# First attention of a four-layer network: four of sixteen query heads' products moved from VectorE to GpSimd

## The chip, the cores and the metric

The kernel runs on one core of a Trainium2 chip. The metric is the time of one execution on the device in microseconds (us); lower is better. The engines are called as the profile calls them: PE is TensorE (PEld its weight loads), DVE is VectorE, ACT is ScalarE, POOL is GpSimd, SP is the engine that issues the DMAs here.

## What is computed

The whole network applies four layers one after another to `x` of shape (32, 128, 144): a rotation built from a matrix exponential (L0), and three transformer layers (L1 to L3). The change touches only the attention of L1, called "attention 0" here. For each of 32 samples and each of 128 tokens, it lets the 16 *heads of the same token* attend to each other (not token to token):

```python
        scale = DH ** (-0.5)                       # DH = 144 / 16 = 9, H = 16
        qkv = x @ qkv_w + qkv_b
        qkv = qkv.reshape(n, t, 3, H, DH)
        q, k, v = (qkv[:, :, 0], qkv[:, :, 1], qkv[:, :, 2])
        attn = jnp.einsum('nthd,ntkd->nthk', q * scale, k)
        attn = jax.nn.softmax(attn, axis=-1)
        out = jnp.einsum('nthk,ntkd->nthd', attn, v)
        out = out.transpose(0, 2, 1, 3).reshape(n, t, d)
        return out @ proj_w + proj_b
```

So every token has its own 16 by 16 score matrix over a depth of 9: 16 x 16 x 9 = 2304 products for the scores and as many for the weighted values.

## The kernel before

Each layer is a stage with its own block of five programs, one for each engine, held together by semaphores. In attention 0 the tokens lie on the 128 partitions and everything of one token lies along the free axis. A step `b` of the stage's loop belongs to a sample; each engine's program calls `step(b, u)` for b from -2 to 35 (`u = b % 2`), with the middle as a hardware loop of two steps. Tiles with a dimension of 2 alternate by `u` (or `w = 1 - u`). One sample passes through the steps as a pipeline; no scheduler is involved, the order on each engine is the order in which the code is written:

- DVE normalises sample b+2 (`hn`, L924); PE turns it and multiplies it with the qkv weights (L828, L829, L856, L857); ACT copies q and k to `qk` (L885) and v to `vv` (L889). This happens in step b for sample b+2.
- DVE forms all 2304 products of q and k of sample b+1 in one instruction (`qk_prod`, L934), sums them over the depth of 9 (`score`, L941), and takes the maximum per head (`top`, L944). `qk_prod` is a single buffer.
- In step b, DVE subtracts the maximum from the scores of sample b (L938, between L934 and L941), ACT takes the exponential and writes it into `pv_prod` (L874).
- The exponentials are then multiplied with the values. POOL does this for keys 0 to 11 of sample b (`weigh`, which the profile shows at L807, 1728 elements), and DVE for keys 12 to 15 one step later (also L807, 576 elements).
- PE sums the 16 keys by multiplying with the identity (L843), DVE forms the reciprocal of the softmax sum and the output (L948, L952), SP sends it through a buffer in DRAM to turn heads and tokens (L913, L915), PE and DVE do the projection and add it to `x` (L850, L956, L927). DVE prepares the next layer's statistics (L960, L963, and in every other step L966 and L967), and POOL raises the variances of two samples to the power -1/2 (L902).

The part of DVE's step in its written order: L924 (`hn`), L927 (add to x), L807 (its 4 keys), L934 (products), L938 (subtract), L941 (reduce), L944 (maximum), L948, L952, L956, L960, L963. POOL's step: L807 (12 keys), and in odd steps L902.

```python
POOL_KEYS = H - 4
pool.wait_ge(S["v_copied"], b + 1)
pool.wait_ge(S["exp_done"], b + 1)
weigh(nc.gpsimd, u, slice(0, POOL_KEYS)).then_inc(S["pv_done"], 1)
```

Of the kernel before, what the change touches and what calls it, by code (L numbers as in the profile page):

```python
# [25 lines left out]
ALU = mybir.AluOpType  # L26
AX = mybir.AxisListType

P = 128
# [4 lines left out]
H = 16  # L34
DH = D // H
# [26 lines left out]
def program(nc, t):  # L62
    ctx = ExitStack()
    with ctx:
# [3 lines left out]
        def sem(name):  # L68
            return ctx.enter_context(nc.semaphore(name))
# [49 lines left out]
        with adapter:  # L119
# [12 lines left out]
            with ExitStack() as c:  # L132
                def tsb(name, shape, dt=F32):
                    return c.enter_context(nc.sbuf_tensor(name, shape, dt))
# [639 lines left out]
        with ExitStack() as c:  # L774
            def tsb(name, shape, dt=F32):
# [6 lines left out]
            qk = tsb("h_qk", [P, 2, 2 * D])  # L782
            vv = tsb("h_v", [P, 2, D])
            qk_prod = tsb("h_qk_prod", [P, H, H, DH])
# [2 lines left out]
            rsum = tsb("h_rsum", [P, H])  # L787
            pv_prod = tsb("h_pv_prod", [P, 2, H, H, DH + 1])
            POOL_KEYS = H - 4
            out_h = tsb("h_out", [P, 2, D])  # L790
            y = tsb("h_y", [P, 2, D])
            at0 = tsb("h_at0", [P, 2, T])
            at1 = tsb("h_at1", [P, 2, T])
            upd = tsb("h_upd", [P, 2, D])
            names = ("set hn_done ht_mm ht_done qkv_mm qk_copied v_copied qk_done score_done max_done sub_done exp_done rsum_done pv_done pv_rest "
                     "pvsum_mm out_done turn_out turn_in y_mm y_done proj_mm upd_done x_new stat_done aggr_done var_new rstd_new").split()
            S = {k: sem("h_" + k) for k in names}
            b_tp, b_mm, b_ty, b_pj = bank[0:4]
# [2 lines left out]
            def has(b, ahead):  # L801

                return not isinstance(b, int) or 0 <= b + ahead < B

            def weigh(eng, u, k):
                n = k.stop - k.start
                return eng.tensor_tensor(pv_prod[:, u, k, :, 0:DH], pv_prod[:, u, k, :, DH].unsqueeze(3).to_broadcast([P, n, H, DH]),  # L807
                                         vv[:, u, k.start * DH:k.stop * DH].rearrange("p (k d) -> p k d", d=DH).unsqueeze(2).to_broadcast([P, n, H, DH]), ALU.mult)

            def drive(eng, step):  # L810
                for b in range(-2, 4):
                    step(b, b % 2)
                with eng.Fori(0, (B - 6) // 2) as i:
                    step(i * 2 + 4, 0)
                    step(i * 2 + 5, 1)
                for b in range(B - 2, B + 4):
                    step(b, b % 2)

            with nc.Block() as block:
                @block.tensor  # L820
                def _(pe):
                    def step(b, u):
                        w = 1 - u
                        if has(b, 2):
                            pe.wait_ge(S["hn_done"], b + 3)
                            if has(b, 1):
                                pe.wait_ge(S["ht_done"], b * 2 + 4)
                            nc.tensor.transpose(b_tp[:, 0:T], hn[:, u, 0:P], ident[:, :])  # L828
                            nc.tensor.transpose(b_tp[0:DT, T:2 * T], hn[:, u, P:D], ident[:, :]).then_inc(S["ht_mm"], 1)  # L829
# [6 lines left out]
                        if has(b, -1):  # L836
# [3 lines left out]
                            for k in range(H):  # L840
                                if k == POOL_KEYS:
                                    pe.wait_ge(S["pv_rest"], b)
# [19 lines left out]
                @block.scalar  # L862
                def _(act):
                    def step(b, u):
                        w = 1 - u
                        if has(b, -3):
                            act.wait_ge(S["y_mm"], b - 2)
                            nc.scalar.copy(at0[:, w, :], b_ty[:, 0:T]).then_inc(S["y_done"], 1)
                            nc.scalar.copy(at1[0:DT, w, :], b_ty[0:DT, T:2 * T]).then_inc(S["y_done"], 1)
                        if has(b, 0):  # L870
                            if has(b, -2):
                                act.wait_ge(S["pvsum_mm"], b - 1)
                            act.wait_ge(S["sub_done"], b + 1)
                            nc.scalar.activation(pv_prod[:, u, :, :, DH].rearrange("p k h -> p h k"), score[:, u, :, :], ACT.Exp, scale=SM).then_inc(S["exp_done"], 1)  # L874
                        if has(b, 2):
                            act.wait_ge(S["ht_mm"], b + 3)
                            if has(b, 1):
                                act.wait_ge(S["qkv_mm"], b + 2)
                            nc.scalar.activation(ht0[:, u, :], b_tp[:, 0:T], ACT.Identity, bias=mod[:, 0, 0, bass.ds(b + 2, 1)], scale=mod[:, 0, 1, bass.ds(b + 2, 1)]).then_inc(S["ht_done"], 1)
                            nc.scalar.activation(ht1[0:DT, u, :], b_tp[0:DT, T:2 * T], ACT.Identity, bias=modt[0:DT, 0, 0, bass.ds(b + 2, 1)], scale=modt[0:DT, 0, 1, bass.ds(b + 2, 1)]).then_inc(S["ht_done"], 1)  # L880
                        if has(b, 2):
                            act.wait_ge(S["qkv_mm"], b + 3)
                            if has(b, 0):
                                act.wait_ge(S["qk_done"], b + 1)
                            nc.scalar.copy(qk[:, u, :], b_mm[:, 0:2 * D]).then_inc(S["qk_copied"], 1)  # L885
                            if has(b, 0):
                                act.wait_ge(S["pv_done"], b + 1)
                                act.wait_ge(S["pv_rest"], b + 1)
                            nc.scalar.copy(vv[:, u, :], b_mm[:, 2 * D:3 * D]).then_inc(S["v_copied"], 1)  # L889

                    drive(nc.scalar, step)

                @block.gpsimd
                def _(pool):
                    def step(b, u):
                        if has(b, 0):
                            pool.wait_ge(S["v_copied"], b + 1)
                            pool.wait_ge(S["exp_done"], b + 1)
                            weigh(nc.gpsimd, u, slice(0, POOL_KEYS)).then_inc(S["pv_done"], 1)
                        if has(b, -4) and u:  # L900
                            pool.wait_ge(S["var_new"], b - 3)
                            nc.gpsimd.tensor_tensor(rstd_all[:, bass.ds(b - 5, 2)], var_all[:, bass.ds(b - 5, 2)], mhalf[:, :].to_broadcast([P, 2]), ALU.pow).then_inc(S["rstd_new"], 2)  # L902

                    drive(nc.gpsimd, step)
                    pool.wait_ge(S["rstd_new"], B)
# [14 lines left out]
                def _(dve):  # L920
                    def step(b, u):
                        w = 1 - u
# [5 lines left out]
                        if has(b, -1):  # L928
                            dve.wait_ge(S["exp_done"], b)
                            weigh(nc.vector, w, slice(POOL_KEYS, H)).then_inc(S["pv_rest"], 1)  # L930
                        if has(b, 1):
                            dve.wait_ge(S["qk_copied"], b + 2)
                            heads = qk[:, w, :].rearrange("p (s h d) -> p s h d", s=2, d=DH)
                            nc.vector.tensor_tensor(qk_prod[:, :, :, :], heads[:, 0].unsqueeze(2).to_broadcast([P, H, H, DH]),  # L934
                                                    heads[:, 1].unsqueeze(1).to_broadcast([P, H, H, DH]), ALU.mult).then_inc(S["qk_done"], 1)
                        if has(b, 0):
                            dve.wait_ge(S["max_done"], b + 1)
                            nc.vector.tensor_tensor(score[:, u, :, :], score[:, u, :, :], top[:, :].unsqueeze(2).to_broadcast([P, H, H]), ALU.subtract).then_inc(S["sub_done"], 1)  # L938
                        if has(b, 1):
                            dve.wait_ge(S["qk_done"], b + 2)  # L940
                            nc.vector.tensor_reduce(score[:, w, :, :], qk_prod[:, :, :, :], AX.X, ALU.add).then_inc(S["score_done"], 1)  # L941
                        if has(b, 1):
                            dve.wait_ge(S["score_done"], b + 2)
# [26 lines left out]
                    nc.vector.memset(at1[:, :, :], 1.0).then_inc(S["set"], 1)  # L970
                    dve.wait_ge(S["set"], 2)
                    drive(nc.vector, step)
                    dve.wait_ge(S["var_new"], B)


        names = ("hn_done ht_mm ht_done qkv_mm qkv_done square_done ssum_done rq_done qkn_done high_done va_done rest_done "
                 "midp_done low_done hi_done lo_done qs_mm qs_done ks_mm ks_done s_mm max_done neg_done q2_mm q2_done st_mm exp_done "
                 "pv_mm ot_done back_mm rsum_done at_done at_mm at_ev proj_mm upd_done x_new stat_done aggr_done var_new rstd_new ms_done set_done ng_mm ng_done ln_done newt_done").split()
        S = {k: sem("a_" + k) for k in names}
# [400 lines left out]
        names = "set hn_done h_mm h_done hi_done lo_done fc1_mm gelu_done fc2_mm upd_done x_new ".split()  # L1380
# [664 lines left out]
```

## Time and profile before

| | |
|---|---|
| median of 3 runs | 1643.5 us (1642.75 to 1643.67) |
| the profiled execution | 1642.23 us, its span 1640.4 us |
| DVE busy over the span | 1119.8 us (68%) |
| POOL busy over the span | 651.2 us (40%) |
| PE busy over the span | 1370.2 us (84%) |
| attention 0 | about 186 to 478 us of the span |

The span is the profiled stretch from the first to the last instruction; the execution's own time is 1.8 us longer. Busy shares over the whole span mix stages with different limits, so the rows further down are taken from the stage of attention 0.

### The profile page before, as it was taken

What the parts mean: (1) busy time and instruction counts of PE and PEld (TensorE: products, weight loads), DVE (VectorE), ACT (ScalarE), POOL (GpSimd) and SP (SyncE); (2) the same over time, 40 slices, a digit from 0 to 9 for tenths busy, and PEclk for the clock granted to TensorE, in tenths of its full rate; (3) what the DMA queues carried; (4) which work ended last, traced back from release to release, by engine and by line L of the source; (5) the groups of instructions that cost most, each with busy time, mean ns of one, the idle gap of its engine ahead of it and who ended that gap; (6) DMA issues with size and microseconds to landing.
All of it is one profiled execution on the core that took longest, in us unless ns stands there. A gap on an engine that the chain in (4) does not pass through costs nothing. (4 is left out here: it accounts for less than half of the span.)

```text
span 1640.4 us, 37835 instructions
## 1 busy us (share of the span) xinstructions
PE 1370.2 (84%) x13177; PEld 1077.3 (66%) x13177; DVE 1119.8 (68%) x3181; ACT 768.6 (47%) x1751; POOL 651.2 (40%) x1001
## 2 busy tenths in 40 slices
PE   6797688778857956888886795799998799999998
PEld 3675367667646844666665684577776588887777
DVE  5786799999956855998986675588887633233222
ACT  2364122222213316988895231698987333333331
POOL 0255244444432316777773231344453322222220
PEclk9988899998988975999999798699999799999999
DMA  3701111111111000000000100100000000000000
GB/s 118 242 2 56 65 16 17 16 18 16 16 34 41 0 32 28 2 1 0 0 2 2 58 0 13 47 2 0 0 1 3 1 8 8 1 6 8 8 8 15
DMA packets 88367, 37.37 MB, mean 23 GB/s; under 512 B 71215, under 2 KB 84595, under 8 KB 87223
## 3 DMA queue, kind: packets, MB, share of 16 engines
q1 hardware_dynamic: 87334, 33.51, 7.9%
q10 hardware_dynamic: 930, 2.50, 0.4%
q8 instruction: 63, 1.03, 0.3%
q14 instruction: 40, 0.33, 0.1%
HBM read 30.65 MB, written 5.35 MB: 22 GB/s over the span
## 5 line engine op out<-in xcount | busy, mean ns | idle before, releaser
L1316 DVE TENSOR_REDUCE a_rmax<-bank 128x8 f32<-128x1024 f32 x128 | 156.5, 1223 | 27.6 <-PE bank L1090 24.6
L807 POOL TENSOR_TENSOR h_pv_prod<-h_pv_prod,h_v 128x1728 f32<-128x1728 f32 x32 | 111.4, 3480 | 158.1 <-ACT h_pv_prod L874 158.1
L843 PE MATMUL bank<-h_pv_prod,ident 128*128 128x160 f32 x1024 | 151.6, 308 | 2.4 <-POOL h_pv_prod L807 2.4
L843 PEld LDWEIGHTS bank<-h_pv_prod,ident 128*128 128x128 f32 x1024 | 146.6, 197 | 4.4 <-DVE h_out L952 1.8
L1797 PE MATMUL bank<-w_main,m_hid 128*128 128x144 f32 x1024 | 146.8, 298 | 0.0
L1843 ACT ACTIVATE m_hid<-bank 128x512 f32<-128x512 f32 x144 | 85.5, 598 | 124.7 <-PE bank L1782 124.6
L1196 ACT ACTIVATE a_pt<-bank 128x512 f32<-128x512 f32 x256 | 136.5, 582 | 7.3 <-PE bank L1101 6.2
L1797 PEld LDWEIGHTS bank<-w_main,m_hid 128*128 128x128 f32 x1024 | 132.9, 195 | 9.7 <-issue 0.8
L1903 DVE SCALAR_TENSOR_TENSOR m_upd<-bank,m_wts,m_upd 128x144 f32<-128x144 f32 x96 | 30.8, 363 | 133.4 <-PE bank L1797 133.4
L1545 ACT ACTIVATE m_hid<-bank 128x512 f32<-128x512 f32 (+1 forms) x80 | 47.7, 597 | 110.6 <-PE bank L1458 110.5
L1297 POOL TENSOR_TENSOR a_stack<-a_rest,a_stack 128x144 bf16<-128x144 f32 x128 | 57.3, 471 | 95.9 <-ACT a_stack L1247 95.9
L1858 POOL TENSOR_TENSOR m_lo<-m_h,m_hi 128x512 fp32r<-128x512 f32 x8 | 10.1, 1265 | 195.2 <-ACT m_hi L1846 195.2
L934 DVE TENSOR_TENSOR h_qk_prod<-h_qk 128x2304 f32<-128x2304 f32 x32 | 81.7, 2552 | 5.2 <-ACT h_qk L885 5.2
L1468 PE MATMUL bank<-w_main,m_hid 128*128 128x144 f32 x512 | 74.9, 289 | 10.9 <-ACT m_hid L1545 10.9
L941 DVE TENSOR_REDUCE h_score<-h_qk_prod 128x256 f32<-128x2304 f32 x32 | 81.5, 2546 | 0.0
L1098 PE MATMUL bank<-a_qs,a_ks 54*128 54x128 bf16 x1024 | 75.5, 221 | 6.5 <-ACT a_pt L1196 6.3
L1468 PEld LDWEIGHTS bank<-w_main,m_hid 128*128 128x128 f32 x512 | 66.8, 189 | 18.6 <-ACT m_hid L1545 18.6
L1122 PE MATMUL bank<-a_pt,a_va 128*32 128x128 f32 x2048 | 69.2, 276 | 6.6 <-ACT a_pt L1196 6.6
L1101 PE MATMUL bank<-a_neg_t,a_pick 64*128 64x128 bf16 x1024 | 74.7, 219 | 0.0
L1564 POOL TENSOR_TENSOR m_lo<-m_h,m_hi 128x512 fp32r<-128x512 f32 x16 | 20.2, 1265 | 132.9 <-ACT m_hi L1527 132.9
L1236 ACT COPY a_ks<-bank 128x1024 bf16<-128x1024 bf16 x64 | 64.3, 1004 | 17.3 <-PE bank L1130 17.3
L1779 PE MATMUL bank<-m_hi,w_hi 128*128 128x512 f32 x144 | 62.5, 434 | 4.3 <-ACT m_hid L1843 4.3
(390 smaller groups left out, 3878.4 us busy)
## 6 DMA issues: line engine op xcount, KB each, us to landing
gate_all<-gates_dram SPq DMA_DIRECT2D x6, 2304.0 KB, 8.5
x_all<-in_x SPq DMA_DIRECT2D x1, 2304.0 KB, 9.6
turned<-h_out SPq DMA_DIRECT2D x32, 72.0 KB, 5.4
h_y<-turned SPq DMA_DIRECT2D x32, 72.0 KB, 1.9
out<-x_all SPq DMA_DIRECT2D x8, 288.0 KB, 2.5
gate_all<-in_skew SPq DMA_DIRECT2D x1, 2048.0 KB
x_all<-in_ada SPq DMA_DIRECT2D x1, 1296.0 KB
w_main<-in_main ACTq DMA_DIRECT2D x1, 1226.0 KB
```

The costliest lines, as they stand in the source:

```text
L807: return eng.tensor_tensor(pv_prod[:, u, k, :, 0:DH], pv_prod[:, u, k, :, DH].unsqueeze(3).to_broadcast([P, n, H, DH]), vv[:, u, k.start * ...
L843: mm = nc.tensor.matmul(b_sum[w][:, 0:H * (DH + 1)], ident[:, :], pv_prod[:, w, k, :, :].rearrange("p h d -> p (h d)"), start=(k == 0), st ...
L934: nc.vector.tensor_tensor(qk_prod[:, :, :, :], heads[:, 0].unsqueeze(2).to_broadcast([P, H, H, DH]), heads[:, 1].unsqueeze(1).to_broadcast ...
L941: nc.vector.tensor_reduce(score[:, w, :, :], qk_prod[:, :, :, :], AX.X, ALU.add).then_inc(S["score_done"], 1)
L1098: nc.tensor.matmul(b_st[e][:, (h % 8) // 2 * T:((h % 8) // 2 + 1) * T], ks[r, p, h // 2, :], qs[r, p, h // 2, :], start=True, stop=False)
L1101: mm = nc.tensor.matmul(b_st[e][:, (h % 8) // 2 * T:((h % 8) // 2 + 1) * T], pick[r, h + e, :], neg_t[r, w, :], start=False, stop=True)
L1122: mm = nc.tensor.matmul(b_ov[r:r + 32, h // 4 * T:(h // 4 + 1) * T], va[:, (v + D_) % 4, h, :], pt[:, u, h, :], start=True, stop=True)
L1196: nc.scalar.activation(pt[:, w, 8 * half + c:8 * half + 8:2, :], b_st[c][:, :].rearrange("p (h t) -> p h t", t=T), ACT.Exp, scale=SM).then ...
L1316: nc.vector.tensor_reduce(rmax[:, 8 * half:8 * half + 8].rearrange("p (j c) -> p c j", c=2), s_pair, AX.X, ALU.max).then_inc(S["max_done"], 1)
L1468: mm = nc.tensor.matmul(b_fc2[s // 2][:, (s % 2) * D:(s % 2 + 1) * D], hid[0:k, e % 2 if experts > 1 else u, m, s * T:(s + 1) * T], wt, st ...
L1797: mm = nc.tensor.matmul(dst[e], hid[:, p, e * (MT - 1) + m, s * T:(s + 1) * T], w_main[l][:, o:o + D], start=False, stop=m == MT - 2)
L1843: nc.scalar.activation(hid[:, p, j, :], b_fc1[(p * TILES + i) % 2][:, :], ACT.Gelu_apprx_tanh).then_inc(S["gelu_done"], 1)
```

## The change

`qk_prod` is split by query head. A helper `meet` forms the products of a slice of query heads with all 16 keys. DVE calls it for heads 0 to 11 (1728 elements in place of 2304), POOL for heads 12 to 15 (576 elements) at the beginning of its step, ahead of its 12 keys of the values. POOL's part waits for the copy of q and k, and for the reduction of the sample before it (`score_done`), since `qk_prod` is a single buffer; it signals `qk_rest`. DVE's reduction and ACT's next copy of q and k wait for `qk_rest` in addition to `qk_done`. No other stage is touched.

```diff
+            DVE_HEADS = H - 4
...
+            def meet(eng, u, q):
+
+                n = q.stop - q.start
+                heads = qk[:, u, :].rearrange("p (s h d) -> p s h d", s=2, d=DH)
+                return eng.tensor_tensor(qk_prod[:, q, :, :], heads[:, 0, q].unsqueeze(2).to_broadcast([P, n, H, DH]),
+                                         heads[:, 1].unsqueeze(1).to_broadcast([P, n, H, DH]), ALU.mult)
...
                             if has(b, 0):
                                 act.wait_ge(S["qk_done"], b + 1)
+                                act.wait_ge(S["qk_rest"], b + 1)
                             nc.scalar.copy(qk[:, u, :], b_mm[:, 0:2 * D]).then_inc(S["qk_copied"], 1)
...
                     def step(b, u):
+                        if has(b, 1):
+                            pool.wait_ge(S["qk_copied"], b + 2)
+                            if has(b, 0):
+                                pool.wait_ge(S["score_done"], b + 1)
+                            meet(nc.gpsimd, 1 - u, slice(DVE_HEADS, H)).then_inc(S["qk_rest"], 1)
                         if has(b, 0):
                             pool.wait_ge(S["v_copied"], b + 1)
...
                         if has(b, 1):
                             dve.wait_ge(S["qk_copied"], b + 2)
-                            heads = qk[:, w, :].rearrange("p (s h d) -> p s h d", s=2, d=DH)
-                            nc.vector.tensor_tensor(qk_prod[:, :, :, :], heads[:, 0].unsqueeze(2).to_broadcast([P, H, H, DH]),
-                                                    heads[:, 1].unsqueeze(1).to_broadcast([P, H, H, DH]), ALU.mult).then_inc(S["qk_done"], 1)
+                            meet(nc.vector, w, slice(0, DVE_HEADS)).then_inc(S["qk_done"], 1)
...
                         if has(b, 1):
                             dve.wait_ge(S["qk_done"], b + 2)
+                            dve.wait_ge(S["qk_rest"], b + 2)
                             nc.vector.tensor_reduce(score[:, w, :, :], qk_prod[:, :, :, :], AX.X, ALU.add).then_inc(S["score_done"], 1)
```

POOL's program in the hardware loop of attention 0, two steps long, stands before as follows; `h_pv_prod` is the tile of the weighted values, and the ISA and REGISTER_ALU rows are waits and counters.

```order
L813 ISA
L807 TENSOR_TENSOR h_pv_prod<-h_pv_prod,h_v 128x192x9
L897 REGISTER_ALU
L807 TENSOR_TENSOR h_pv_prod<-h_pv_prod,h_v 128x192x9
L901 REGISTER_ALU
L902 ISA
L902 TENSOR_TENSOR rstd_all<-var_all,mhalf 128x2
L813 REGISTER_ALU
```

With the change the same loop reads as follows; L810 is the line of `meet` and `h_qk_prod` the tile of products of q and k, L815 the line of `weigh`, L916 the power.

```order
L821 ISA
L908 REGISTER_ALU
L810 TENSOR_TENSOR h_qk_prod<-h_qk 128x576
L815 TENSOR_TENSOR h_pv_prod<-h_pv_prod,h_v 128x192x9
L906 REGISTER_ALU
L810 TENSOR_TENSOR h_qk_prod<-h_qk 128x576
L815 TENSOR_TENSOR h_pv_prod<-h_pv_prod,h_v 128x192x9
L915 REGISTER_ALU
L916 ISA
L916 TENSOR_TENSOR rstd_all<-var_all,mhalf 128x2
```

Each POOL step has one instruction more, which stands directly behind the 12 keys of the step before (in every other step behind the power).

DVE's program in the first step of the same loop, from the normalisation to the maximum, stands before as follows.

```order
L924 TENSOR_SCALAR h_hn<-x_all,mean_all,rstd_all 128x144
L926 REGISTER_ALU
L927 ISA
L927 TENSOR_TENSOR x_all<-x_all,h_upd 128x144
L929 REGISTER_ALU
L807 TENSOR_TENSOR h_pv_prod<-h_pv_prod,h_v 128x64x9
L934 TENSOR_TENSOR h_qk_prod<-h_qk 128x2304
L937 REGISTER_ALU
L938 TENSOR_TENSOR h_score<-h_score,h_top 128x256
L941 TENSOR_REDUCE h_score<-h_qk_prod 128x256
L944 TENSOR_REDUCE h_top<-h_score 128x16
```

With the change it is the following.

```order
L938 TENSOR_SCALAR h_hn<-x_all,mean_all,rstd_all 128x144
L940 REGISTER_ALU
L941 ISA
L941 TENSOR_TENSOR x_all<-x_all,h_upd 128x144
L943 REGISTER_ALU
L815 TENSOR_TENSOR h_pv_prod<-h_pv_prod,h_v 128x64x9
L810 TENSOR_TENSOR h_qk_prod<-h_qk 128x1728
L949 REGISTER_ALU
L950 TENSOR_TENSOR h_score<-h_score,h_top 128x256
L954 TENSOR_REDUCE h_score<-h_qk_prod 128x256
L957 TENSOR_REDUCE h_top<-h_score 128x16
```

Nothing is moved on DVE: the products (L810) have 1728 elements in place of 2304, at the same place, and the reduction (L954) still reads all of them.

## Rows read from the trace of the kernel before

**Rows 1.** The page's first line.

```profile
span 1640.4 us, 37835 instructions
```

**Rows 2.** Windows: stretch, busy us and instructions of PE, PEld, DVE, ACT, POOL; clock, DMA.

```profile
186.00:478.00 292.00, 234.34 (x1401) 193.97 (x1402) 262.28 (x403) 71.58 (x222) 121.71 (x46) 0.95 0.15 16
300.00:340.00 40.00, 33.12 (x213) 28.15 (x212) 37.88 (x56) 10.67 (x34) 17.24 (x7) 1.00 0.14 17
```

**Rows 3.** Timeline, one step: start us, duration us, engine, line, operation, [idle before].

```profile
336.81 0.42 DVE L938 TENSOR_TENSOR h_score<-h_score,h_top 128x256 f32<-128x256 f32 x1
337.15 2.54 DVE L941 TENSOR_REDUCE h_score<-h_qk_prod 128x256 f32<-128x2304 f32 x1
...
338.07 3.48 POOL L807 TENSOR_TENSOR h_pv_prod<-h_pv_prod,h_v 128x1728 f32<-128x1728 f32 x1 [4.35 <-ACT h_pv_prod L874]
...
340.69 0.40 ACT L885 COPY h_qk<-bank 128x288 f32<-128x288 f32 x1 [2.21 <-PE bank L857]
...
341.51 0.35 DVE L924 TENSOR_SCALAR h_hn<-x_all,mean_all,rstd_all 128x144 f32 x1
...
342.00 0.75 DVE L807 TENSOR_TENSOR h_pv_prod<-h_pv_prod,h_v 128x576 f32<-128x576 f32 x1
...
342.49 4.53 PE L843 MATMUL bank<-h_pv_prod,ident 128*128 128x160 f32 x32
342.67 2.55 DVE L934 TENSOR_TENSOR h_qk_prod<-h_qk 128x2304 f32<-128x2304 f32 x1
...
345.13 0.42 DVE L938 TENSOR_TENSOR h_score<-h_score,h_top 128x256 f32<-128x256 f32 x1
...
348.39 0.25 DVE L948 RECIPROCAL h_rsum<-bank 128x16 f32<-128x16 f32 x1
```

**Rows 4.** Timeline, the next step, which follows POOL's power.

```profile
350.38 0.70 POOL L902 TENSOR_TENSOR rstd_all<-var_all,mhalf 128x2 f32 x1 [0.44 <-DVE var_all L967]
350.56 0.35 DVE L924 TENSOR_SCALAR h_hn<-x_all,mean_all,rstd_all 128x144 f32 x1 [0.36 <-issue]
...
351.04 0.75 DVE L807 TENSOR_TENSOR h_pv_prod<-h_pv_prod,h_v 128x576 f32<-128x576 f32 x1
...
351.71 2.55 DVE L934 TENSOR_TENSOR h_qk_prod<-h_qk 128x2304 f32<-128x2304 f32 x1
...
354.18 0.42 DVE L938 TENSOR_TENSOR h_score<-h_score,h_top 128x256 f32<-128x256 f32 x1
```

**Rows 5.** Lines L934, L807 and L843: duration ns min/median/max, first and last start.

```profile
L934 DVE TENSOR_TENSOR h_qk_prod<-h_qk x32: 2544/2553/2559, 191.9 to 456.4; 128x2304 f32<-128x2304 f32 x32
L807 POOL TENSOR_TENSOR h_pv_prod<-h_pv_prod,h_v x32: 3462/3480/3497, 201.4 to 465.7; 128x1728 f32<-128x1728 f32 x32
L843 PE MATMUL bank<-h_pv_prod,ident x1024: 299/299/604, 205.5 to 474.9; 128*128 128x160 f32 x171
```

**Rows 6.** Timeline, start of attention 0: a POOL instruction and a DVE instruction in it.

```profile
201.43 3.47 POOL L807 TENSOR_TENSOR h_pv_prod<-h_pv_prod,h_v 128x1728 f32<-128x1728 f32 x1 [16.50 <-ACT h_pv_prod L874]
...
203.43 1.56 DVE L924 TENSOR_SCALAR h_hn<-x_all,mean_all,rstd_all 128x144 f32<-128x144 f32 x1
```

**Rows 7.** Timeline, end of attention 0: a DVE instruction and POOL's power.

```profile
470.42 0.75 DVE L807 TENSOR_TENSOR h_pv_prod<-h_pv_prod,h_v 128x576 f32<-128x576 f32 x1
470.44 1.29 POOL L902 TENSOR_TENSOR rstd_all<-var_all,mhalf 128x2 f32<-128x2 f32 x1 [1.21 <-DVE var_all L967]
```

**Rows 8.** Timeline, two stretches of layer 3's experts: POOL among DVE instructions.

```profile
1290.94 0.34 DVE L1930 TENSOR_SCALAR m_hn<-x_all,mean_all,rstd_all 128x128 f32<-128x128 f32 x1
1291.05 1.37 POOL L1861 TENSOR_TENSOR m_hi<-m_h,m_hi 64x512 fp32r<-64x512 f32 x1
1291.20 1.27 DVE L1930 TENSOR_SCALAR m_hn_st<-x_all,mean_all,rstd_all 128x64 f32<-128x64 f32 x1
...
1297.66 1.49 POOL L1871 TENSOR_TENSOR m_bias<-m_bias,m_term 128x576 f32<-128x576 f32 x1
1297.67 1.57 DVE L1930 TENSOR_SCALAR m_hn<-x_all,mean_all,rstd_all 128x128 f32<-128x128 f32 x1
```

**Rows 9.** Lines L1868 and L1871 on POOL: duration ns min/median/max.

```profile
L1868 POOL TENSOR_TENSOR m_term<-b,m_wts x24: 1152/1154/1157, 1296.4 to 1581.7; 128x576 f32<-128x576 f32 x24
L1871 POOL TENSOR_TENSOR m_bias<-m_bias,m_term x24: 1397/1402/1544, 1297.7 to 1582.9; 128x576 f32<-128x576 f32 x24
```

More of the change, by code:

```diff
@@ L794, in program @@
             upd = tsb("h_upd", [P, 2, D])
-            names = ("set hn_done ht_mm ht_done qkv_mm qk_copied v_copied qk_done score_done max_done sub_done exp_done rsum_done pv_done pv_rest "
+            names = ("set hn_done ht_mm ht_done qkv_mm qk_copied v_copied qk_done qk_rest score_done max_done sub_done exp_done rsum_done pv_done pv_rest "
                      "pvsum_mm out_done turn_out turn_in y_mm y_done proj_mm upd_done x_new stat_done aggr_done var_new rstd_new").split()
```

## The prediction, made before the changed kernel ran

> **What bounds the kernel now.** The change lies in one stage, so I read the windows first, to see which engine fills that stage. Attention 0 takes 292 of 1640.4 us, and DVE is busy in 262 of them [rows 1, 2]. In the middle DVE has 37.88 us of 40, against 33.12 for PE and 17.24 for POOL [rows 2]. So POOL looks like an engine with room, and DVE is the engine to relieve.
>
> Then the timeline of one step, to see whether DVE's order alone sets the pace. From one L938 (336.81) to the next (345.13) are 8.32 us; to the one after (354.18) 9.05, because that step also makes means and variances and closes the loop [rows 3, 4]. DVE is never short of input: PE's sum L843 ends at 347.02, and the reciprocal that needs it starts at 348.39 because DVE comes to it only then, which is 1.37 us of slack [rows 3]. q and k are copied by 341.09, and their products start at 342.67 [rows 3]. So what is taken off DVE comes off the step, and what is added to DVE's chain is added to it, 32 times [rows 5].
>
> The third thing to read is where POOL works. Its 12 keys run from 338.07 to 341.55 [rows 3]. In that stretch DVE reduces (one input in SBUF) or reads PSUM. The instructions of DVE that read two SBUF tensors (L927, L807, L934, L938) all lie outside it, from 341.78 on. That layout matters, as the next part shows.
>
> **What comes off.** DVE's products shrink from 2304 to 1728 elements. 2304 take 2.553 us [rows 5], and DVE's other product of the same kind, 576 elements, takes 0.75 [rows 3]: 1.80 us for 1728 elements more, or 1.04 ns for one. 576 fewer save 0.60 us a step. All of it would come off the step: 32 x 0.60 = 19.2 us.
>
> **What is added on POOL.** 576 products of two SBUF operands. The new form is not in the trace. The nearest rows are POOL's own 576-element instructions: 1.154 us where an operand is one value a partition for each row, 1.402 for two full operands [rows 9]. A third of the weighing would be 1.16 [rows 5], but that one spreads each exponential over 9 elements, while the new one reads 9 different values of both operands. So I take 1.40, with 1.15 as the lower bound. POOL itself has the time: 3.48 + 1.40 is far under 8.32.
>
> **Where it lands.** POOL's program is in order. The new product of step b stands behind the 12 keys of step b-1, which end at 341.55; both of its waits are long met by then (copy at 341.09, reduction at 339.69) [rows 3]. So it starts at about 341.6, just when DVE begins L924, L927, L807 and L934. In the other kind of step it stands behind the power, which ends at 351.08, in the middle of DVE's L807 [rows 4]. It can't come earlier in either, and DVE's reduction now waits for it.
>
> **What happens when the two meet.** Three places of the trace show it. POOL's 12 keys run from 201.43 to 204.90; DVE's L924, begun inside them at 203.43, takes 1.56 us in place of 0.35 and ends at 204.99 [rows 3, 6]. In reverse, DVE's L807 runs at 470.42, and POOL's power begun 0.02 us later takes 1.29 us in place of 0.70, while L807 keeps its 0.75 [rows 4, 7]. That L807 is a product of two SBUF tensors, the kind that the new one meets. And with a queue on both sides, POOL gets in between: L1930 runs 0.34 us, POOL's instruction begun inside it comes next, and DVE's following one lasts 1.27 us and ends 0.05 us after POOL's [rows 8]. So one engine stands still while the other works, and the work of both adds up.
>
> The Trainium skill says this as a rule, in "SBUF — State Buffer", section "Who interferes with whom": a DVE instruction with two SBUF inputs and a GpSimd instruction that reads SBUF exclude each other for the length of the whole instruction, and the second one to issue waits. The trace agrees in the three places above. By that rule POOL's room is no room in the part of the step where this product lands.
>
> **The price of the meeting.** How much DVE loses is read off the same rows. Against a POOL instruction of 1.49 us, DVE's L1930 takes 1.57 in place of 0.34, a loss of 1.23, which is 0.26 less than POOL's duration; against one of 1.37 us it loses at least 1.27 - 0.34 = 0.93, 0.44 less [rows 8]; L924 behind the 12 keys ends 0.09 after POOL and needs 0.35, so it gets going about 0.26 before POOL's recorded end [rows 3, 6]. The start and end of a POOL instruction thus overlap with DVE by about a quarter of a microsecond. DVE's loss is then 1.40 - 0.25 = 1.15 us, once a step, whichever of L927, L807, L934 or L938 is the one held.
>
> **The sum.** A step changes by 1.15 - 0.60 = +0.55 us, and 32 of them by +17.6 us. The added waits (DVE's and ACT's on the new semaphore) I cost at nothing: POOL's product ends before L934 or inside the step, some two microseconds ahead of the reduction; if that cover is gone, it is the second rival below. ACT's copy of q and k waits for a product that is long done. PE is delayed with DVE's L924 in the one kind of step by up to 1.15 us, DVE by 0.55 behind it, so of the slack of 1.37 us some 0.8 is left. The profiled execution took 1642.2 us (its span 1640.4); 1642.2 + 17.6 = 1659.8. The median of the runs shown is 1.3 us above the profiled execution, so I say **1661 us**.
>
> Its own bounds: with the cheapest POOL product and the smallest loss seen, 1.15 - 0.26 = 0.89, the step grows by 0.29 and the kernel by 9 us, 1653. With 1.40 and nothing overlapped, plus some 0.1 us for getting in and out, the loss is 1.50, the step grows by 0.90, and the kernel by 29 us, 1672.
>
> **Rivals.**
>
> First, the whole POOL instruction is lost (1.40 a step, net +0.80, +26 us, 1669). The rows above speak for 0.26 less, but all of them are with short DVE instructions whose own beginning may hide under POOL's end; with a 1.95 us product that may be another amount. It is inside the bounds just given. The rule of the skill named above, taken literally, gives this number.
>
> Second, DVE keeps the port: its four instructions follow each other without a gap, POOL waits through all of them, and starts only after L938, so that the reduction waits about 1.3 us for the new semaphore. Then everything after shifts, POOL's 12 keys end earlier against DVE's next L924, and the next product of POOL runs partly beside L956 to L963, which read PSUM or one tensor. That step loses only about 0.45. Mean loss 0.88, net +0.28, +9 us, 1652. Against it: in rows 8 POOL came in between two DVE instructions at the first chance.
>
> Third, the other side: the two products do not exclude each other, since what is seen with L1930 and L924 are short one-tensor instructions, and the power in rows 7 is a single case. Then the step falls by 0.60, POOL's product ends before DVE's of 1.95 us, and the kernel takes 1643.5 - 19.2 = 1624. It decides at a loss of 0.60 us a step: under that the change gains. For it speaks only that the exact pair is in no row; against it L807 in rows 7, a product of two SBUF tensors like L934.
>
> Fourth, the sums on PE become the bound. L843 takes 4.53 us at a granted clock of 1.00 and single ones have taken twice their median (604 against 299 ns) [rows 3, 5]. At half the clock the sum would take 9.06 us, 4.5 more than now against about 0.8 us left, so some 3.7 us for each step in which the clock is low. Five such steps more than before would be +18 us on top, about 1680. The stage's mean clock is 0.95 now [rows 2], and a longer step lowers PE's share of it only from 33.1 us of 40 to about 31.
>
> **How the numbers follow.** The forecast with its bounds, the first rival included, 0.78 (0.12 of it the first rival); the second rival 0.07; the third 0.07; the fourth 0.04; and 0.04 that POOL's product proves so cheap or so well placed that loss and saving cancel. A measurement of this kernel can tell about 0.2%, 3.3 us, from no change. Slower is then 0.78 + 0.07 + 0.04 = 0.89, no change 0.04, faster 0.07. The range from 1651 to 1673 holds the forecast's bounds and the second rival.
>
> **What the profile after would show.** DVE's products (L810) at about 1.95 us where nothing holds them; DVE idle nowhere more than before, but one of L924, L927, L807 (now L815) or L934 (now L810) in each step about 1.15 us longer than now, ending within 0.1 us of POOL's L810. POOL's L810 at 1.40 us, or more where it waits for a DVE instruction to finish. L938 to L938 (now L950) at 8.9 and 9.6 us in place of 8.32 and 9.05. The stage some 18 us longer and all later stages as before. The prediction is wrong if POOL's L810 overlaps with DVE's L810 and both keep their lengths (third rival), if DVE's reduction waits for POOL (second), or if the reciprocal waits for PE (fourth).

## The result, and the profile after

The changed kernel takes 1664.1 us (median of 4 runs, 1660.8 to 1665.2) against 1643.6 for the kernel before on the same chip. The ratio is 1.0123, with a 95% interval from 1.0105 to 1.0140: slower by 1.2%, or 20.5 us. The forecast was 1661, slower. The profiled execution took 1663.2 us, its span is 1661.3, 20.9 more than before.

The page's first lines show the busy time of the engines over the span.

```profile
span 1661.3 us, 37930 instructions
## 1 busy us (share of the span) xinstructions
PE 1378.9 (83%) x13177; PEld 1084.1 (65%) x13177; DVE 1137.1 (68%) x3181; ACT 768.4 (46%) x1751; POOL 704.4 (42%) x1033
```

DVE was to be relieved of 32 x 0.60 us, and is busy for 17 us *more* than the 1119.8 of before. That is the first thing to see: a held instruction counts as busy. POOL has 32 instructions and 53 us more.

Next the durations of the instructions that the change touches (ns min/median/max, first and last start).

```profile
L810 DVE TENSOR_TENSOR h_qk_prod<-h_qk x32: 1943/1947/3099, 191.3 to 476.6; 128x1728 f32<-128x1728 f32 x32
L810 POOL TENSOR_TENSOR h_qk_prod<-h_qk x32: 1315/1343/3106, 191.3 to 476.5; 128x576 f32<-128x576 f32 x32
L938 DVE TENSOR_SCALAR h_hn<-x_all,mean_all,rstd_all x32: 350/1099/1551, 185.5 to 465.6; 128x144 f32 x26, 128x144 f32<-128x144 f32 x6
```

The saving is there: DVE's product has a median of 1.947 us against 2.553 [rows 5]. But the normalisation, untouched by the change, has a median of 1.10 us where [rows 3] had 0.35, and the longest product takes 3.10. The timeline of two steps says why (start us, duration us; only DVE's and POOL's rows up to the subtraction are kept).

```profile
343.33 0.70 POOL L916 TENSOR_TENSOR rstd_all<-var_all,mhalf 128x2 f32 x1 [0.44 <-DVE var_all L980]
343.50 0.35 DVE L938 TENSOR_SCALAR h_hn<-x_all,mean_all,rstd_all 128x144 f32 x1 [0.36 <-issue]
343.77 0.30 DVE L941 TENSOR_TENSOR x_all<-x_all,h_upd 128x144 f32 x1
343.99 0.75 DVE L815 TENSOR_TENSOR h_pv_prod<-h_pv_prod,h_v 128x576 f32<-128x576 f32 x1
344.00 1.94 POOL L810 TENSOR_TENSOR h_qk_prod<-h_qk 128x576 f32<-128x576 f32 x1
344.66 3.10 DVE L810 TENSOR_TENSOR h_qk_prod<-h_qk 128x1728 f32<-128x1728 f32 x1
...
347.68 0.41 DVE L950 TENSOR_TENSOR h_score<-h_score,h_top 128x256 f32<-128x256 f32 x1
...
352.36 1.32 POOL L810 TENSOR_TENSOR h_qk_prod<-h_qk 128x576 f32<-128x576 f32 x1
352.37 1.41 DVE L938 TENSOR_SCALAR h_hn<-x_all,mean_all,rstd_all 128x144 f32 x1
353.70 0.30 DVE L941 TENSOR_TENSOR x_all<-x_all,h_upd 128x144 f32 x1
353.92 0.75 DVE L815 TENSOR_TENSOR h_pv_prod<-h_pv_prod,h_v 128x576 f32<-128x576 f32 x1
354.59 1.94 DVE L810 TENSOR_TENSOR h_qk_prod<-h_qk 128x1728 f32<-128x1728 f32 x1
...
356.46 0.41 DVE L950 TENSOR_TENSOR h_score<-h_score,h_top 128x256 f32<-128x256 f32 x1
```

In the first of the two steps, behind the power, POOL's product begins 0.01 us after DVE's L815, is held by it (1.94 us in place of 1.32), and then holds DVE's own product (3.10 in place of 1.95), which ends 1.82 us after POOL's. In the next step POOL's product gets in 0.01 us ahead of the normalisation, which takes 1.41 in place of 0.35 and ends 0.10 after it. The loss is 1.15 us in the one kind of step and 1.06 in the other. From L950 to L950 are 8.78 us across the held normalisation and 9.58 across the power and the held product, where no wait is added; before, they were 8.32 and 9.05 [rows 3, 4]. That is +0.46 and +0.53, or 15.8 us in 16 steps of each kind.

The rest is in the waits. This is DVE's wait for PE's sums in steps from 230 to 457 us (us in total, times, longest).

```profile
DVE h_rsum L961 <- PE bank L851: 5.2, 6, 0.9
```

With a seventh behind 457 us, DVE waits 0.86 us for PE in seven steps, and such a step takes 10.56 us in place of 9.58. Before, DVE waited four times in this stretch, 0.35 us at most, and these four steps took 8.64 to 8.78 us in place of 8.32, 1.6 us more in all. One of the seven in PE's timeline:

```profile
353.92 0.33 PE L836 MATMUL bank<-ident,h_hn 128*128 128x128 f32 x1 [2.75 <-DVE h_hn L938]
...
354.41 6.21 PE L851 MATMUL bank<-h_pv_prod,ident 128*128 128x160 f32 x32
...
363.35 0.32 PE L836 MATMUL bank<-ident,h_hn 128*128 128x128 f32 x1 [0.79 <-DVE h_hn L938]
...
363.84 4.53 PE L851 MATMUL bank<-h_pv_prod,ident 128*128 128x160 f32 x32
```

And the granted clock in windows of 2 us of the same stretch (after the five engines' busy times: clock, DMA share, GB/s).

```profile
352.00:354.00 2.00, 0.08 (x1) 0.09 (x2) 1.83 (x5) 0.00 (x0) 1.68 (x2) 1.00 0.47 33
354.00:356.00 2.00, 2.00 (x12) 1.90 (x13) 2.00 (x2) 0.58 (x3) 0.00 (x0) 0.73 0.07 4
356.00:358.00 2.00, 2.00 (x10) 2.00 (x9) 2.00 (x3) 1.03 (x3) 0.23 (x1) 0.50 0.00 0
```

In the steps with the held normalisation PE is idle for 2.75 us where it was idle for 1.35; in the steps with the power its pause shrank, from 2.09 us to 1.49 or less. In the step shown the clock is granted at 0.50 (1.2 of 2.4 GHz) behind the long pause, the sums take 6.21 us in place of 4.53, and DVE waits. Not every such pause is followed by this: of the thirteen of 2.73 to 2.77 us between 236 and 470 us, seven are followed by sums of 5.90 to 6.22 us, six by sums of 4.53 to 4.56. Before, four of twelve pauses of 2.09 us were followed by sums of 5.73 to 6.24 us. They cost little, since the sums then ended 1.36 us before DVE came for them; behind the held normalisation it is 0.76.

### The profile page after: what moved, and what is told of

Its sections match the earlier page's. It is cut to its first block and busy times, and to the rows that moved or that the text cites. A ratio compares the mean times of both kernels' runs of the same rounds, so it can differ in the third digit from the quotient of the medians.

```text
span 1661.3 us, 37930 instructions
## 1 busy us (share of the span) xinstructions
PE 1378.9 (83%) x13177; PEld 1084.1 (65%) x13177; DVE 1137.1 (68%) x3181; ACT 768.4 (46%) x1751; POOL 704.4 (42%) x1033
## 5 line engine op out<-in xcount | busy, mean ns | idle before, releaser
L851 PE MATMUL bank<-h_pv_prod,ident 128*128 128x160 f32 x1024 | 159.4, 318 | 2.0 <-POOL h_pv_prod L815 2.0
L815 POOL TENSOR_TENSOR h_pv_prod<-h_pv_prod,h_v 128x1728 f32<-128x1728 f32 x32 | 111.3, 3477 | 109.8 <-ACT h_pv_prod L882 109.8
L851 PEld LDWEIGHTS bank<-h_pv_prod,ident 128*128 128x128 f32 x1024 | 154.4, 206 | 3.8 <-DVE h_out L965 2.3
L1871 POOL TENSOR_TENSOR m_lo<-m_h,m_hi 128x512 fp32r<-128x512 f32 x8 | 10.1, 1268 | 195.7 <-ACT m_hi L1859 195.7
L954 DVE TENSOR_REDUCE h_score<-h_qk_prod 128x256 f32<-128x2304 f32 x32 | 81.3, 2540 | 1.3 <-POOL h_qk_prod L810 1.3
L810 DVE TENSOR_TENSOR h_qk_prod<-h_qk 128x1728 f32<-128x1728 f32 x32 | 77.2, 2412 | 5.2 <-ACT h_qk L894 5.2
L1481 PEld LDWEIGHTS bank<-w_main,m_hid 128*128 128x128 f32 x512 | 66.8, 189 | 18.6 <-ACT m_hid L1558 18.6
```

Of the source, the lines that this page charges most:

```text
L810: return eng.tensor_tensor(qk_prod[:, q, :, :], heads[:, 0, q].unsqueeze(2).to_broadcast([P, n, H, DH]), heads[:, 1].unsqueeze(1).to_broad ...
L851: mm = nc.tensor.matmul(b_sum[w][:, 0:H * (DH + 1)], ident[:, :], pv_prod[:, w, k, :, :].rearrange("p h d -> p (h d)"), start=(k == 0), st ...
L1481: mm = nc.tensor.matmul(b_fc2[s // 2][:, (s % 2) * D:(s % 2 + 1) * D], hid[0:k, e % 2 if experts > 1 else u, m, s * T:(s + 1) * T], wt, st ...
```

## The experiments

Each kernel was timed in turn with the kernel before on one chip; ratios are to that, with their 95% intervals. The kernel before took 1642.9 us in the first group (e1 to e4), 1643.5 in the second (e5, e6, e7, e9) and 1640.5 beside e8.

**e1, the loss alone.**

```diff
-                            meet(nc.gpsimd, 1 - u, slice(DVE_HEADS, H)).then_inc(S["qk_rest"], 1)
+                            meet(nc.gpsimd, 1 - u, slice(DVE_HEADS, H), spare[:, :, :, :]).then_inc(S["qk_rest"], 1)
...
-                            meet(nc.vector, w, slice(0, DVE_HEADS)).then_inc(S["qk_done"], 1)
+                            meet(nc.vector, w, slice(0, H)).then_inc(S["qk_done"], 1)
```

> POOL makes its 576 products as in the changed kernel, with the same waits and signals, but into a tile of its own that nobody reads, and DVE makes all 2304 itself. Theory (the two engines exclude each other at SBUF): the loss stands alone, 1.1 us in each of 32 steps, +35 us, about 1679 us; one DVE instruction a step is about 1.1 us longer. PE's slack stays at 1.37 minus 1.1, so few waits for PE. Rival (nothing excludes; the changed kernel lost by the added wait of the reduction and by PE starting late): POOL's product costs nothing beside DVE, 1643 to 1650 us.

Measured: 1680.0 us, ratio 1.0223 (1.0201 to 1.0245), +37 us. POOL's product, of use to nobody and far from filling POOL, costs 37 us. Behind the power it reads as follows.

```profile
353.31 0.75 DVE L816 TENSOR_TENSOR h_pv_prod<-h_pv_prod,h_v 128x576 f32<-128x576 f32 x1
353.32 1.93 POOL L811 TENSOR_TENSOR h_spare<-h_qk 128x576 f32<-128x576 f32 x1
353.98 3.69 DVE L811 TENSOR_TENSOR h_qk_prod<-h_qk 128x2304 f32<-128x2304 f32 x1
```

DVE's product of 2304 elements takes 3.69 in place of 2.55: the loss is 1.14, the same as for 1728 elements. It goes by POOL's instruction, not by DVE's. POOL writes into a tile of its own here, so the loss isn't one of the shared tile either.

**e2, a POOL instruction that only writes.**

```diff
-                            meet(nc.gpsimd, 1 - u, slice(DVE_HEADS, H)).then_inc(S["qk_rest"], 1)
+                            nc.gpsimd.tensor_tensor(tiny[:, :], mhalf[:, 0:1], mhalf[:, 0:1], ALU.mult)
+                            nc.gpsimd.memset(spare[:, :], 0.0).then_inc(S["qk_rest"], 1)
...
-                            meet(nc.vector, w, slice(0, DVE_HEADS)).then_inc(S["qk_done"], 1)
+                            meet(nc.vector, w, slice(0, H)).then_inc(S["qk_done"], 1)
```

> As the run before it, but in place of POOL's product stands a multiplication of one element and then a memset of 1536 elements (about 1.3 us), which reads nothing in SBUF. Theory in its narrow form (a DVE product of two SBUF tensors is held only by a POOL instruction that reads): in the steps behind POOL's power, where the product meets L815 and L810, nothing is held; the other steps depend on whether the normalisation L938 is held by a write. 1644 to 1662 us. Theory in its wide form (any POOL instruction holds DVE): as the run before, about 1679 us. Rival (nothing excludes): 1643 to 1646 us with L938 at 0.35 us everywhere.

Measured: 1661.6 us, ratio 1.0110 (1.0093 to 1.0128). The two kinds of steps come apart:

```profile
346.71 2.55 DVE L812 TENSOR_TENSOR h_qk_prod<-h_qk 128x2304 f32<-128x2304 f32 x1
346.78 1.38 POOL L912 MEMSET h_spare<- 128x1536 f32 x1
...
353.86 0.21 POOL L911 TENSOR_TENSOR h_tiny<-mhalf 128x1 f32<-128x1 f32 x1
353.87 1.60 DVE L941 TENSOR_SCALAR h_hn<-x_all,mean_all,rstd_all 128x144 f32 x1
353.99 1.40 POOL L912 MEMSET h_spare<- 128x1536 f32 x1
```

The memset lies wholly inside DVE's product of two SBUF tensors, and both keep their lengths. In another step the product begins 0.60 us after a memset (226.81 and 226.21 us) and keeps its 2.54 us too, so it isn't held in either order. The normalisation, with one SBUF tensor and two scalars, begins beside the one-element product and is held until the memset's end (1.60 us against 0.35). So of the POOL instructions tried the product is held only by those that read, the normalisation also by one that writes.

Thirteen steps of the stage have this held normalisation. That costs 1.2 us in each of twelve and 1.5 in one, 15.8 us. Seven steps are 0.35 to 0.44 us longer by waits of DVE for PE, 2.8 us, and the 1.6 us of such waits in the kernel before fall away. Together these are 17.0 us in the profiled stage; the medians of the runs differ by 18.6.

**e3, the saving alone.**

```diff
-                            nc.vector.tensor_tensor(qk_prod[:, :, :, :], heads[:, 0].unsqueeze(2).to_broadcast([P, H, H, DH]),
-                                                    heads[:, 1].unsqueeze(1).to_broadcast([P, H, H, DH]), ALU.mult).then_inc(S["qk_done"], 1)
+                            nc.vector.tensor_tensor(qk_prod[:, 0:DVE_HEADS, :, :], heads[:, 0, 0:DVE_HEADS].unsqueeze(2).to_broadcast([P, DVE_HEADS, H, DH]),
+                                                    heads[:, 1].unsqueeze(1).to_broadcast([P, DVE_HEADS, H, DH]), ALU.mult).then_inc(S["qk_done"], 1)
```

> The kernel before with DVE's product cut to 12 heads and nothing on POOL; the products of the last four heads are left out (they are zero). The saving stands alone: 32 x 0.60 = 19.2 us less, 1624 us, if PE keeps its slack of 1.37 - 0.60 = 0.77 us; if PE's clock falls in some steps, up to 6 us of it are lost, 1630.

Measured: 1623.8 us, ratio 0.9884 (0.9867 to 0.9900), -19.1 us. Nothing of the saving is lost to PE. Saving and loss add up: +37.1 - 19.1 = +18.0, against +20.5 for the change; the 2.5 us between them lie within the intervals of the three ratios.

**e4, POOL's product behind DVE's share of the weighing.**

```diff
+                            if has(b, -1):
+                                pool.wait_ge(S["pv_rest"], b)
                             meet(nc.gpsimd, 1 - u, slice(DVE_HEADS, H)).then_inc(S["qk_rest"], 1)
```

> The changed kernel, with POOL's product waiting in addition for DVE's own share of the weighing (L815) of the same step. Theory: nothing holds the normalisation any more, so PE starts in time, and the 0.87 us waits of DVE for PE vanish (about -6 us); but DVE's product L810 has the port first, POOL waits behind it, and the subtraction L950 or the reduction is late by 1.1 to 1.3 us instead. About 1658 us (1654 to 1663). Rival (the loss was the late start of PE alone): 1624 to 1645 us.

Measured: 1660.7 us, ratio 1.0111 (1.0094 to 1.0128). Its timeline:

```profile
353.85 1.95 DVE L810 TENSOR_TENSOR h_qk_prod<-h_qk 128x1728 f32<-128x1728 f32 x1
354.10 2.89 POOL L810 TENSOR_TENSOR h_qk_prod<-h_qk 128x576 f32<-128x576 f32 x1 [1.37 <-DVE h_pv_prod L815]
355.71 1.56 DVE L952 TENSOR_TENSOR h_score<-h_score,h_top 128x256 f32<-128x256 f32 x1
```

Now DVE's product is first, POOL's is held by it (2.89 us in place of 1.32), and then holds the subtraction (1.56 in place of 0.42): a loss of 1.14 again, at another place. That the late start of PE was the whole loss is refuted. The profiled span is 3.1 us shorter than the changed kernel's, but the two ratios (1.0111 and 1.0123) are not clear of each other. In nine steps DVE's subtraction goes ahead of POOL's waiting product, and the reduction waits for that product instead:

```profile
316.97 3.23 POOL L810 TENSOR_TENSOR h_qk_prod<-h_qk 128x576 f32<-128x576 f32 x1 [1.37 <-DVE h_pv_prod L815]
...
318.59 0.42 DVE L952 TENSOR_TENSOR h_score<-h_score,h_top 128x256 f32<-128x256 f32 x1
...
320.31 2.55 DVE L956 TENSOR_REDUCE h_score<-h_qk_prod 128x256 f32<-128x2304 f32 x1 [1.30 <-POOL h_qk_prod L810]
```

So POOL does not always get in at the first chance. These waits, eight of them between 230 and 457 us, take the place of the held subtraction, and such a step is 0.25 us longer than one with the hold (9.11 us against 8.86, 9.84 against 9.59).

From 230 to 457 us DVE never waits for PE. But the slow sums are still there: eight of the twelve pauses of PE above 2.4 us are followed by sums of 5.45 to 6.21 us. One of them:

```profile
325.90 0.33 PE L836 MATMUL bank<-ident,h_hn 128*128 128x128 f32 x1 [2.88 <-DVE h_hn L940]
...
326.53 6.04 PE L851 MATMUL bank<-h_pv_prod,ident 128*128 128x160 f32 x32
```

They cost nothing since DVE's loss now lies behind the normalisation: at full clock the sums end 1.9 us or more before DVE comes for them, against 0.76 behind the held normalisation.

**e5, the same gate, and DVE reads q from PSUM.** ACT makes a second copy of q into one of two PSUM banks (`bank` in the profile) that this stage did not use, so DVE's product has one input in SBUF.

```diff
+            b_q = bank[6:8]
...
-                return eng.tensor_tensor(qk_prod[:, q, :, :], heads[:, 0, q].unsqueeze(2).to_broadcast([P, n, H, DH]),
+                mine = heads[:, 0] if eng is nc.gpsimd else b_q[u][:, 0:D].rearrange("p (h d) -> p h d", d=DH)
+                return eng.tensor_tensor(qk_prod[:, q, :, :], mine[:, q].unsqueeze(2).to_broadcast([P, n, H, DH]),
...
                             nc.scalar.copy(qk[:, u, :], b_mm[:, 0:2 * D]).then_inc(S["qk_copied"], 1)
+                            nc.scalar.copy(b_q[u][:, 0:D], b_mm[:, 0:D]).then_inc(S["q_copied"], 1)
...
+                            if has(b, -1):
+                                pool.wait_ge(S["pv_rest"], b)
...
                             dve.wait_ge(S["qk_copied"], b + 2)
+                            dve.wait_ge(S["q_copied"], b + 2)
```

> The gated kernel of the run e4, and DVE's product reads q from a PSUM bank (ACT copies q there as well; k still comes from SBUF), so that it has one input in SBUF. Theory (only DVE instructions with two SBUF inputs, or the normalisation, exclude a POOL instruction that reads): POOL's 1.32 us lie wholly beside DVE's 1.95, nothing is held, the step falls by 0.60 less some 0.07 for PSUM, 1624 to 1629 us, faster than the kernel before. Rival (POOL and DVE exclude each other whatever DVE reads): as e4, about 1661.

Measured: 1625.8 us, ratio 0.9894 (0.9878 to 0.9911): faster than the kernel before by 17 us, and 35 us faster than e4, from which it differs only in where DVE reads q and in ACT's copy that puts it there.

```profile
349.08 1.95 DVE L812 TENSOR_TENSOR h_qk_prod<-bank,h_qk 128x1728 f32<-128x1728 f32 x1
...
349.33 1.34 POOL L812 TENSOR_TENSOR h_qk_prod<-h_qk 128x576 f32<-128x576 f32 x1 [1.36 <-DVE h_pv_prod L817]
...
350.95 0.41 DVE L956 TENSOR_TENSOR h_score<-h_score,h_top 128x256 f32<-128x256 f32 x1
```

The two products lie side by side with their own lengths, and the subtraction is not held.

**e6, the PSUM operand alone,** on the kernel before:

```diff
-                            nc.vector.tensor_tensor(qk_prod[:, :, :, :], heads[:, 0].unsqueeze(2).to_broadcast([P, H, H, DH]),
+                            nc.vector.tensor_tensor(qk_prod[:, :, :, :], b_q[w][:, 0:D].rearrange("p (h d) -> p h d", d=DH).unsqueeze(2).to_broadcast([P, H, H, DH]),
```

> The kernel before (all 2304 products on DVE, none on POOL), with q read from PSUM and ACT's extra copy. It prices the PSUM operand: 0 to 0.1 us a step, 1643 to 1647 us under either theory. If it were itself faster than before, e5 would prove less.

Measured: 1642.7 us, ratio 0.9994 (0.9984 to 1.0004): no difference. The product has a median of 2.551 us against 2.553. The gain of e5 is not one of PSUM by itself.

**e7, q from PSUM without the gate.** Against e5:

```diff
-                            if has(b, -1):
-                                pool.wait_ge(S["pv_rest"], b)
```

> The changed kernel with q from PSUM, without the gate. Theory: in every other step POOL's product meets the normalisation and holds it for 1.06 us; in the steps behind the power it waits for DVE's L815 and then runs free beside the product. 16 x 1.06 - 32 x 0.55 = about -1, and some 0.87 us waits for PE on top: 1642 to 1649 us. Rival: 1661 to 1664, as the changed kernel.

Measured: 1643.1 us, ratio 0.9994 (0.9984 to 1.0003). In a step behind the power POOL's product waits for L817 and then runs free beside DVE's:

```profile
334.61 0.75 DVE L817 TENSOR_TENSOR h_pv_prod<-h_pv_prod,h_v 128x576 f32<-128x576 f32 x1
334.62 1.94 POOL L812 TENSOR_TENSOR h_qk_prod<-h_qk 128x576 f32<-128x576 f32 x1
...
335.28 1.95 DVE L812 TENSOR_TENSOR h_qk_prod<-bank,h_qk 128x1728 f32<-128x1728 f32 x1
```

The other steps don't go as forecast. In all but one of them from 236 us on POOL's product waits for ACT's copy of q and k and misses the normalisation. In eight it comes ahead of DVE's share of the weighing and holds that, by 1.14 us:

```profile
359.22 1.47 POOL L812 TENSOR_TENSOR h_qk_prod<-h_qk 128x576 f32<-128x576 f32 x1 [0.25 <-ACT h_qk L896]
359.41 1.89 DVE L817 TENSOR_TENSOR h_pv_prod<-h_pv_prod,h_v 128x576 f32<-128x576 f32 x1
```

In four it comes later still and holds nothing, but DVE waits 0.68 to 0.90 us for PE. So the time lies in the forecast range, but not by the forecast's way. PSUM alone gets 21 us back of the change's loss; the gate alone gets back nothing that is clear of noise; it takes both for a gain.

**e8, two heads in place of four,** on the changed kernel:

```diff
-            DVE_HEADS = H - 4
+            DVE_HEADS = H - 2
```

> The changed kernel with 14 heads on DVE and 2 on POOL (288 elements, about 0.75 us by 0.16 + 2.03 ns an element). Theory: the loss shrinks with POOL's instruction, to about 0.5 us a step, the saving to 0.30: +0.20 us a step, +6 us, 1648 to 1655. If a fixed price a meeting were what costs (rival), the loss would stay at about 1.1 and the kernel come to 1643 + 26 = 1669.

Measured: 1647.3 us, ratio 1.0041 (1.0027 to 1.0055), +6.8 us. POOL's product has a median of 0.77 us, and the normalisation beside it takes 0.86 in place of 0.35: a loss of 0.51. Behind the power DVE's product takes 2.82 in place of 2.25, a loss of 0.57. The loss shrinks with POOL's instruction.

```profile
346.88 0.78 POOL L810 TENSOR_TENSOR h_qk_prod<-h_qk 128x288 f32<-128x288 f32 x1
346.90 0.86 DVE L938 TENSOR_SCALAR h_hn<-x_all,mean_all,rstd_all 128x144 f32 x1
```

**e9, e5 with five heads on POOL:**

```diff
-            DVE_HEADS = H - 4
+            DVE_HEADS = H - 5
```

> As e5, with 11 heads on DVE (1584 elements, 1.80 us) and 5 on POOL (720, about 1.62 us). Theory: 0.15 us a step less than e5, 1619 to 1625 us, as long as POOL's product ends before the subtraction; it starts some 0.2 us after DVE's, so it just does. Rival (PE is the bound by then, or the subtraction is held): no gain or a loss against e5.

Measured: 1623.1 us, ratio 0.9875 (0.9859 to 0.9892), the fastest kernel here. Against e5 the intervals overlap; the steps of the traces show the gain, 7.57 and 8.32 us against 7.71 and 8.45. POOL's product takes 1.63 us, and its end touches the subtraction (0.46 in place of 0.41):

```profile
346.48 1.80 DVE L812 TENSOR_TENSOR h_qk_prod<-bank,h_qk 128x1584 f32<-128x1584 f32 x1
...
346.73 1.63 POOL L812 TENSOR_TENSOR h_qk_prod<-h_qk 128x720 f32<-128x720 f32 x1 [1.37 <-DVE h_pv_prod L817]
...
348.19 0.46 DVE L956 TENSOR_TENSOR h_score<-h_score,h_top 128x256 f32<-128x256 f32 x1
```

By these ends a sixth head would run into it, which is an estimate; it was not tried.

## Why the prediction was right, and where it was off

- **What bounds the stage.** DVE's order sets the step: shown by e3, where taking 0.60 us off it took 19.1 us off the kernel, 19.2 forecast.
- **The saving.** 0.60 us a step forecast, 0.606 measured (2.553 to 1.947).
- **POOL's price.** 1.40 us taken between 1.15 and 1.40; it is 1.32, nearer to the row of two full operands than to the cheap one.
- **Where it lands.** Right in both kinds of steps: at the normalisation, and 0.01 us behind the start of DVE's L815 after the power. The prediction put the second "in the middle" of that instruction (L807 before), but its own rows have the power's end 0.04 us behind the start, at 351.08 and 351.04.
- **The exclusion.** Right, and now shown: e1 against e3, and above all e4 against e5. The rule of the Trainium skill named ahead ("SBUF — State Buffer", "Who interferes with whom") holds in both of its parts that could be tried here: a product with two SBUF inputs is held by a POOL instruction that reads, not by one that only writes (e2), and not if one input comes from PSUM (e5). The prediction was too generous in one point: of its three places only the one in rows 7 has a DVE instruction with two SBUF tensors. L924 and L1930 have one such tensor and two scalars; they show that the engines exclude each other there, not this rule. And the rule's whole instruction is a little more than what DVE loses, as the next point says.
- **The loss a step.** 1.15 forecast; 1.15 and 1.06 measured. POOL's product takes 1.32 us unheld, so 0.17 us of it is not lost against DVE's product and 0.26 against the normalisation, where 0.25 of 1.40 was taken. That the first of the two came out at 1.15 is luck: POOL was put 0.08 too long and the overlap 0.08 too long. The first rival (all of POOL's duration, 1669) is refuted by the same rows, the second (POOL waits through DVE's four instructions) by the timeline of this kernel, though e4 shows its picture in nine steps. The third (no exclusion, 1624) is refuted, though e5 shows that its time is to be had.
- **PE at nothing.** This step failed in size. The slack at full clock was rightly put at some 0.8 us (0.76 measured), and the cost at nothing. But in seven steps the sums took up to 1.7 us longer at the lower clock and used the slack up. That is 7 x 0.98 = 6.8 us, less 1.6 for the four steps of the kernel before. With the 15.8 us of the held instructions the sum is 21.0, against 20.9 in the spans; the forecast's sum was 17.6. So a term of 5.2 us is missing in it, and the held instructions were put 1.8 us too high; the two errors partly cancel, and that the time came within 3 us of the forecast is luck to that extent.
- **The sign that came.** The prediction called itself wrong if the reciprocal waits for PE, and it does, in seven steps. It is the fourth rival in small: 0.98 us in such a step and not 3.7, since the sums took 6.21 us and not the 9.06 of half the clock throughout.
- **What makes the wait.** It is the lost slack more than the clock. e1 has the same pauses of 2.75 us and slower sums behind nine of twelve, but a slack of 1.36 us, and waits of 0.28 at most; e4 has the slower sums and 1.9 us of slack, and no wait. What brings the clock down stays open. In e3, e5 and e9, where no pause from 236 us to the stage's last steps is over 1.5 us, all these sums run at full clock, and behind pauses of 2 us and more some are slow in every kernel that has such pauses; but equal pauses were followed by either, no held normalisation is needed for it (e4), and the pause was not varied by itself.

## What to carry to other kernels

An idle share of POOL is not free room for DVE's work: look at which instructions of DVE stand beside the place where POOL's will land, and count their inputs in SBUF. A POOL instruction that reads SBUF, next to a DVE instruction with two SBUF inputs, cost DVE its own duration less 0.2 us here, 1.15 us for a saving of 0.6. One input isn't enough to be safe: the normalisation, with one tensor in SBUF, was held as well. And what DVE loses ahead of PE's work also eats the slack of PE's results. If work is to be split between the two, let DVE take an operand from PSUM and start POOL's part with it: the same split then gained 17 us here, and 20 with one head more.

## What the runs showed of the hardware that was not expected

- A DVE product of two float32 operands costs the same with one of them in PSUM: 2.551 us for 2304 elements against 2.553 (e6 and [rows 5]).
- The normalisation, 144 elements with one SBUF tensor and two scalars, is held even by a POOL memset (1.60 us against 0.35, e2), while a product of two SBUF tensors is not.
- POOL's power of two elements takes 0.70 us and holds nothing in its later part: the normalisation begun 0.18 us after it keeps its 0.35 us [rows 4], and after the change likewise (343.33 and 343.50 above).
- POOL's product costs about 0.18 us and 2.0 ns an element: 0.76 us for 288, 1.34 for 576, 1.63 for 720 (medians in e8, e5 and e9 of those that are not held). A memset of 1536 elements takes 1.37 to 1.40.
- Who gets in is not fixed. In the changed kernel POOL's waiting product goes ahead of DVE's next instruction; in nine steps of e4 DVE's next one goes first.
- With DVE relieved, PE's clock stayed up: from 230 to 430 us it is 1.00 in e3, e5 and e9, where the kernel before is at 0.97 and falls to half in four steps. The pauses of PE are shorter there (in e5 0.75 and 1.49 us ahead of its first instruction of a step, against 1.35 and 2.09); that they are the cause is not shown.
